# Spike counting for the last two row tiles spread over ScalarE, TensorE and two sums on VectorE

### What is the reference?

```python
h = layernorm(x) * (1 + ca) + sa
x = x + ga * causal_attention(h)
h = layernorm(x) * (1 + cb) + sb
y = square(relu(h @ W_fc.T)) @ W_proj.T
# five steps of a leaky neuron driven by the constant current y
mem = 0
for step in range(5):
    reset = (mem > 1)
    mem = 0.9 * mem + y - reset
    spikes += (mem > 1)
out = x + gb * spikes / 5
```

### Which lines change?

For tile 6 ScalarE takes, for each threshold, the sign of a multiple of y minus an odd-valued edge (plus or minus one, never zero), as five bf16 planes. TensorE adds the residual (through the identity) and half of each plane (through half the identity) in bank 0. VectorE adds 5/2 to the sum and multiplies by the gate in one instruction. Half the identity is made by ScalarE, and the five columns of edges by GpSimd, in the middle of the kernel. For tile 7 VectorE puts thresholds 0, 1 and 2 on `spikes` and 3 and 4 on a second tile, `upper`, taking turns; it then joins the two and multiplies by the gate.

```diff
+            def sum_signs(o):                       # TensorE, after down(7)
+                dst = bank("SUM", o)
+                pe.wait_ge(x1_step[o], 3)
+                claim("SUM", o)
+                mm(dst[:, 0:D], ident[:, :], spikes[:, o, :], start=True, stop=False)
+                pe.wait_ge(half_ready, 1)
+                for n in range(NUM_STEPS):
+                    pe.wait_ge(sign_step, n + 1)
+                    last = mm(dst[:, 0:D], half_ident[:, :], signs[:, n, :], start=False, stop=n == NUM_STEPS - 1)
+                last.then_inc(step_done, 1)
...
+            def halve_identity():                   # ScalarE, between split_wfc() and exponential(6)
+                act.wait_ge(const_step, 5)
+                fn(half_ident[:, :], ident[:, :], ACT.Copy, scale=0.5).then_inc(half_ready, 1)
+
+            def sign(n):
+                if n == 0:
+                    act.wait_ge(*done("DN", SIGNED))
+                    act.wait_ge(edges_ready, NUM_STEPS)
+                fn(signs[:, n, :], bank("DN", SIGNED)[:, 0:D], ACT.Sign, scale=edges[n][0], bias=edge_sb[:, n:n + 1])\
+                    .then_inc(sign_step, 1)
...
             store(3)
+            sign(0)
+            sign(1)
+            sign(2)
+            sign(3)
+            sign(4)
             store(6)
             store(7)
...
+            def gate_signed(o):                     # VectorE
+                dve.wait_ge(*done("SUM", o))
+                v.scalar_tensor_tensor(y_out[:, o, :], bank("SUM", o)[:, 0:D], NUM_STEPS / 2, gate_row[:, :], ALU.add, ALU.mult)\
+                    .then_inc(output_step[o], 1)
+
+            def lower_count(n):
...
+                v.scalar_tensor_tensor(spikes[:, o, :], bank("DN", o)[:, 0:D], thetas[n], spikes[:, o, :], ALU.is_gt, ALU.add)\
+                    .then_inc(output_step[o], 1)
+
+            def upper_count(n):
+                src = bank("DN", NO - 1)[:, 0:D]
+                if n == 3:
+                    v.tensor_scalar(upper[:, :], src, thetas[n], None, ALU.is_gt).then_inc(upper_step, 1)
+                else:
+                    dve.wait_ge(upper_step, 1)
+                    v.scalar_tensor_tensor(upper[:, :], src, thetas[n], upper[:, :], ALU.is_gt, ALU.add).then_inc(upper_step, 1)
+
+            def join_counts():
...
+                v.tensor_tensor(total[:, :], spikes[:, o, :], upper[:, :], ALU.add).then_inc(output_step[o], 1)
+
+            def gate_total():
...
+                v.tensor_tensor(y_out[:, o, :], total[:, :], gate_row[:, :], ALU.mult).then_inc(output_step[o], 1)
...
             threshold(5, 2)
-            threshold(6, 0)
             threshold(5, 3)
-            threshold(6, 1)
             threshold(5, 4)
-            threshold(7, 0)
-            threshold(6, 2)
-            threshold(7, 1)
-            threshold(6, 3)
-            threshold(7, 2)
-            threshold(6, 4)
-            threshold(7, 3)
-            gate_output(6)
-            threshold(7, 4)
-            gate_output(7)
+            lower_count(0)
+            upper_count(3)
+            lower_count(1)
+            upper_count(4)
+            lower_count(2)
+            gate_signed(6)
+            join_counts()
+            gate_total()
...
+            def sign_edges():                       # GpSimd, between split_wfc_low() and deviation2_shifted(0)
+                for n in range(NUM_STEPS):
+                    g.memset(edge_sb[:, n:n + 1], edges[n][1]).then_inc(edges_ready, 1)
```

More of the change, by code:

```diff
@@ L46, in spike_thresholds, with between @@
     return thetas
+def between(theta):
+    above = np.nextafter(np.float32(theta), np.float32(9))
+    for factor in range(1, 1 << 16, 2):
+        low, high = np.float32(factor) * np.float32(theta), np.float32(factor) * above
+        edge = np.nextafter(low, np.float32(np.inf))
+        if float(edge) < float(high) and factor * theta < float(edge) < factor * float(above):
+            return float(factor), -float(edge)
+    raise ValueError(theta)
 def build(nc, x, w_qk, w_mod_a, w_gate_v, w_mod_b, w_fc_t, w_proj_t, out):
@@ L102, in build @@
     FILL_BANK = 7
+    SIGNED = 6
+    edges = [between(theta) for theta in thetas]
     KEY_LOW_FROM_BANK = [3]
@@ L122, in build @@
         minus_half = sb("minus_half", [P, 2])
+        edge_sb, half_ident = sb("edge_sb", [P, NUM_STEPS]), sb("half_ident", [P, P], BF16)
         x_in = sb("x_in", [P, NT, D])
@@ L172, in build @@
         spikes = sb("spikes", [P, NT, D])
+        signs = sb("signs", [P, NUM_STEPS, D], BF16)
+        upper, total = sb("upper", [P, D]), sb("total", [P, D])
         y_out = sb("y_out", [P, NT, D])
@@ L208, in build @@
         output_step = sems("output_step", NO)
+        upper_step = sem("upper_step")
+        edges_ready, half_ready, sign_step = sem("edges_ready"), sem("half_ready"), sem("sign_step")
         block = ctx.enter_context(nc.Block())
@@ L305, in readers @@
                     return [(square_step[2 * i + rest[1]], 2 if rest in SQUARE_FROM_BANK else 1)]
+                if kind == "SUM":
+                    return [(output_step[i], 1)]
+                if i == SIGNED:
+                    return [(sign_step, NUM_STEPS)]
                 return [(output_step[i], NUM_STEPS)]
@@ L548, in _ @@
             down(7)
+            sum_signs(6)
         @block.scalar
@@ L563, in store @@
             def store(o):
-                act.wait_ge(output_step[o], NUM_STEPS + 1)
+                act.wait_ge(output_step[o], {SIGNED: 1, NO - 1: NUM_STEPS}.get(o, NUM_STEPS + 1))
                 act.dma_start(out_v[:, part_rows(o), :], y_out[:, part_rows(o), :]).then_inc(stored, 16)
@@ L707, in _ @@
             split_wfc()
+            halve_identity()
             exponential(6)
@@ L918, in gate_output @@
                 v.tensor_tensor(y_out[:, own, :], spikes[:, own, :], gate, ALU.mult).then_inc(output_step[o], 1)
+            def gate_signed(o):
[3 more added lines that the diff above has]
+            def lower_count(n):
+                o = NO - 1
+                if n == 0:
+                    dve.wait_ge(*done("DN", o))
+                    dve.wait_ge(x1_step[o], 3)
+                else:
+                    dve.wait_ge(output_step[o], n)
+                v.scalar_tensor_tensor(spikes[:, o, :], bank("DN", o)[:, 0:D], thetas[n], spikes[:, o, :], ALU.is_gt, ALU.add)\
[4 more added lines that the diff above has]
+                    v.tensor_scalar(upper[:, :], src, thetas[n], None, ALU.is_gt).then_inc(upper_step, 1)
+                else:
+                    dve.wait_ge(upper_step, 1)
+                    v.scalar_tensor_tensor(upper[:, :], src, thetas[n], upper[:, :], ALU.is_gt, ALU.add).then_inc(upper_step, 1)
+            def join_counts():
+                o = NO - 1
+                dve.wait_ge(output_step[o], 3)
+                dve.wait_ge(upper_step, 2)
+                v.tensor_tensor(total[:, :], spikes[:, o, :], upper[:, :], ALU.add).then_inc(output_step[o], 1)
+            def gate_total():
+                o = NO - 1
+                dve.wait_ge(output_step[o], 4)
+                v.tensor_tensor(y_out[:, o, :], total[:, :], gate_row[:, :], ALU.mult).then_inc(output_step[o], 1)
             statistics1(0)
@@ L1121, in _ @@
             split_wfc_low()
+            sign_edges()
             deviation2_shifted(0)
```

### What does the profiler show before the change?

How to read it: one execution, slowest core, us unless ns; L and a number is a source line. 1 busy time by engine, 2 the same in 40 slices (tenths; PEclk the granted TensorE clock), 3 DMA queues, 4 the chain that set the end, 5 groups by cost and what they waited for, 6 DMA issues and landing times.

```text
span 50.8 us, 1137 instructions; the slowest of 8 cores (50.1 to 50.8 us)
## 1 busy us (share of the span) xinstructions
PE 45.3 (89%) x345; PEld 41.7 (82%) x345; DVE 39.6 (78%) x157; ACT 30.5 (60%) x73; POOL 25.4 (50%) x50
## 2 busy tenths in 40 slices
PE   3996999999999999999999999999999999996000
PEld 3663469899999998899999999999999999995000
DVE  0005499999999999699997993988999099899940
ACT  0363679688968999979166677584357925800000
POOL 5800829791997000460084969530543892965100
PEclk9999999999999999999999999999999999999997
DMA  0399897100000000000000000000000000006141
GB/s 0 48 313 180 161 265 259 66 0 0 0 0 6 13 6 0 0 0 0 0 0 0 13 0 0 0 0 0 0 0 0 0 6 13 0 0 203 37 121 52
DMA packets 2598, 2.24 MB, mean 44 GB/s; under 512 B 288, under 2 KB 2336, under 8 KB 2592
## 3 DMA queue, kind: packets, MB, share of 16 engines
q1 hardware_dynamic: 1728, 1.57, 11.8%
q10 hardware_dynamic: 864, 0.59, 4.1%
HBM read 1.64 MB, written 0.52 MB: 43 GB/s over the span
## 4 chain that ended last, share of the span: by engine, by line
PE 79%; DVE 8%; DMA 8%; issue 1%
PE psum L440 16%; PE psum L473 11%; PE psum L265 9%; PE psum L267 9%; PE psum L266 9%; PE psum L429 8%; DMA qk_sb<-w_qk 8%; DVE spikes L911 7%; PE psum L323 4%; PE psum L404 4%; PE psum L387 3%; PE psum L448 2%; PE psum L329 2%; DVE y_out L918 1%; PE psum L336 1%
## 5 line engine op out<-in xcount | busy, mean ns | idle before, releaser
L911 DVE SCALAR_TENSOR_TENSOR spikes<-psum,spikes 128x128 f32<-128x128 f32 x40 | 8.9, 282 | 1.6 <-PE psum L473 1.3
L440 PE MATMUL psum<-values,probs_t 128*128 128x128 f32 x72 | 9.2, 275 | 0.0
L440 PEld LDWEIGHTS psum<-values,probs_t 128*128 128x128 f32 x72 | 8.6, 192 | 0.0
L473 PE MATMUL psum<-wproj_sb,act 128*128 128x128 f32 x64 | 7.6, 275 | 0.0
L473 PEld LDWEIGHTS psum<-wproj_sb,act 128*128 128x128 f32 x64 | 7.4, 192 | 0.0
L634 ACT ACTIVATE probs<-logits,neg_max 128x128 f32<-128x128 f32 (+7 forms) x8 | 6.2, 772 | 0.8 <-DVE neg_max L849 0.8
L663 ACT ACTIVATE relu<-psum 128x512 f32<-128x512 f32 x8 | 4.6, 597 | 3.3 <-PE psum L267 3.1
L849 DVE CUSTOM_DVE_ANT_0 logits<-psum,mask 128x128 f32<-128x128 f32 (+7 forms) x8 | 5.7, 734 | 0.0
L805 DVE BATCH_NORM_STATS2 stats<-x_in 128x6 f32<-128x128 f32 x8 | 1.9, 280 | 4.4 <-DMA x_in<-x 4.4
L265 PE MATMUL psum<-h_h,wfc_h 128*128 128x256 f32 x16 | 4.9, 304 | 0.0
L429 PE MATMUL psum<-ident,probs 128*128 128x128 f32 x36 | 4.7, 272 | 0.0
(11 more groups left out here) (119 smaller groups left out, 112.7 us busy)
## 6 DMA issues: line engine op xcount, KB each, us to landing
x_in<-x SPq DMA_DIRECT2D x4, 128.0 KB, 4.4
out<-y_out SPq DMA_DIRECT2D x5, 64.0 KB, 1.6
wfc_sb<-w_fc_t SPq DMA_DIRECT2D x1, 256.0 KB, 6.8
wproj_sb<-w_proj_t SPq DMA_DIRECT2D x1, 256.0 KB, 7.0
mod_b_sb<-w_mod_b SPq DMA_DIRECT2D x1, 192.0 KB, 6.7
out<-y_out ACTq DMA_DIRECT2D x3, 64.0 KB, 1.6
qk_sb<-w_qk ACTq DMA_DIRECT2D x1, 129.5 KB, 3.8
mod_a_sb<-w_mod_a ACTq DMA_DIRECT2D x1, 128.0 KB, 4.4
```

What stands on the lines that cost most here:

```text
L440: last = mm(dst[:, 0:D], probs_t[t][:, k, :], values[:, k, :], start=k == 0, stop=k == t)
L473: last = mm(dst[:, i * P:(i + 1) * P], act2[c][:, j, own], wproj_sb[:, j, :], start=j == 0, stop=j == NF - 1)
L911: v.scalar_tensor_tensor(spikes[:, own, :], src, thetas[n], spikes[:, own, :], ALU.is_gt, ALU.add)\
```

### How fast was the old version?

| What | us |
|---|---|
| Time, median of 3 runs | 53.26 (52.76 to 53.27) |
| The profiled execution's own time | 52.66 |
| Its span on the slowest core, core 5 | 50.8 |
| TensorE matmul busy | 45.3 (89%) |
| VectorE busy | 39.6 (78%) |
| ScalarE busy | 30.5 (60%) |
| GpSimd busy | 25.4 (50%) |

### Faster or slower?

Change in run time: -0.58%.

| What | us | ratio to the kernel before |
|---|---|---|
| Before, median | 53.27 | |
| Changed, median | 52.86 | 0.9942 (0.9914 to 0.9971) |
| Before, run again with the experiments, median | 52.68 | |
| Changed, run again with the experiments, median | 52.62 | 0.9947 (0.9909 to 0.9984) |

The change makes the kernel 0.6% faster: 0.0058 x 53.27 = 0.31 us, between 0.15 and 0.46. The ratios compare undisturbed runs alone, which is why they aren't the ratios of the medians.

What follows compares the result with a forecast made beforehand. VectorE's queue was taken to bound the kernel's end; its last gate would end 0.45 us earlier, with half the identity absorbed, so 53.26 - 0.45 = 52.8 us, range 52.3 to 53.5.

Steps and rivals of the forecast that it cites:

- VectorE sets the end: Kernel's end: VectorE works without a gap until 48.82 us, though tile 7's y is there at about 46.6; only a store follows.
- With the queue shorter VectorE waits for tile 7's y: After tile 7's last product: VectorE waits for y at 46.6 us rather than working off a backlog.
- The walk through VectorE's last eight instructions: VectorE's end, from tile 7's first comparison at 46.63 us to the last gate's end near 48.35: 0.45 us earlier than before.
- lower 1 at 46.95: Start in us of tile 7's second comparison on the first sum, with dependent instructions about 0.32 us apart.
- The sum is just in time, and each further 0.1 us is lost in full: Tile 6's gate on VectorE: sum there at about 47.5 us, gate due at 47.5; further delay is lost in full.
- The price of 48.0: Tile 6's gate on VectorE: if its sum comes only at 48.0 us, the whole gain is gone.
- A plane is 0.36 us, with a pitch of 0.27: ScalarE's five sign planes for tile 6: 278 ns plus 82 each, overlapping to a 0.27 us pitch, ending at 47.2 us.
- a table load goes in ahead of the planes: ScalarE before the planes: Sign not loaded, 1.28 us load, end 0.75 us later, time 54.0; chance of slower overall 0.18.
- Half the identity is absorbed: ScalarE between two exponentials: making it costs about 0.2 us, expected to be absorbed as TensorE's chain doesn't pass through them.

### Why the prediction came out right, and which of its terms was off

The prediction was 52.8 us, 0.45 us faster; measured were 52.86 us and a ratio of 0.9942 (0.9914 to 0.9971), that is 0.31 us. That the two times agree within 0.1 us is partly luck: measured again, the kernels took 52.68 and 52.62 us.

The main cause: VectorE was still working off comparisons when the last y came from TensorE, and the change moves tile 6's share of them to ScalarE and TensorE, which were idle or about to be. What was left behind tile 7's last product, up to the end of the last gate (the last stretch), fell from 2.24 to 1.84 us on every core. Two parts make up the 0.40 us. Tile 6 on planes with tile 7 left on one sum has a last stretch of 2.02 us, 0.22 less than before, and gave a ratio of 0.9959 (0.9935 to 0.9982). The two sums for tile 7 take off the other 0.18 us, but only when tile 6 is gone from VectorE's queue: with tile 6 still counted there they made the last stretch 2.44 us and the kernel slower, 1.0067 (1.0040 to 1.0094).

- "VectorE sets the end." It holds. TensorE's last product was done 2.24 us before the last gate's end; with the change it is 1.84 us, and the difference of 0.40 us is what the kernel gains in its traces. The interval of the measured 0.31 us, 0.15 to 0.46, has it inside.
- "With the queue shorter VectorE waits for tile 7's y." It holds: the chain of waits goes from that product to tile 7's first comparison with 0.02 us between.
- The walk through VectorE's last eight instructions is the term that was mis-sized: 1.72 us from tile 7's first start to the end, where the trace has 48.51 - 46.71 = 1.80. The step was "lower 1 at 46.95", tile 7's second comparison on the first sum, put 0.32 us after the first one, since a dependent instruction was priced at 0.32. But a comparison on the other sum stands between the two, and in these traces each start is at least 0.20 us behind the one before, dependent or not. So it starts 47.12 - 46.71 = 0.41 us after the first. The prediction had this pitch of about 0.2 us itself and didn't apply it; carried on, the slip put tile 6's gate 0.87 us after the first comparison, where it starts at 1.00. The join, put 0.25 us behind the gate where it takes 0.20, gave a little of that back. In a queue that takes turns between two sums the 0.20 us is the limit, and the dependence costs nothing; only the pair at the end (join, last gate) pays 0.31. Adding up eight instructions so gives 6 x 0.20 + 0.31 + 0.29 = 1.80, and the forecast gain would have been 0.39 us.
- "The sum is just in time, and each further 0.1 us is lost in full." The times of the parts were close: planes end 0.6 us after tile 7's y in both, the sum was forecast 0.9 us after it and ends 47.56 - 46.68 = 0.88 us after. As VectorE itself comes to the gate later than forecast (1.03 us after), there is 0.1 us to spare, so the first 0.1 us isn't lost. With three more sign instructions ahead of the five planes, which held them back by 0.77 us, the last gate moved by 0.68 us and the kernel became slower than before, 1.0050 (1.0035 to 1.0066): beyond the slack the statement is true. The price of 48.0 for a gate that loses the whole gain, 1.4 us after tile 7's last product, is borne out too: the late gate starts 47.89 - 46.18 = 1.71 us after it and loses 0.28 us more than the gain, which puts the limit at 1.43. With planes and sum left out, so that tile 6's gate had nothing to wait for, VectorE's last gate started at the same place, 1.52 us after tile 7's first comparison beside 1.51.
- "A plane is 0.36 us, with a pitch of 0.27." The trace has 0.371 us and (1.40 - 0.37) / 4 = 0.26 us. The Trainium skill (ScalarE: Activation LUTs, What ACT_TABLE_LOAD costs) puts an activation with a bias column at 280 ns + 0.833 ns an element, 387 ns here as an estimate, and the overlap of neighbours at 93 ns; the trace is a little below the first and, with an overlap of 0.371 - 0.257 = 0.114 us, a little above the second.
- That a table load goes in ahead of the planes was named as the way to a slower kernel, with 54.0 us. It didn't come: the trace has one table load in the whole kernel, as before.
- "Half the identity is absorbed." It holds: making it moves one exponential of ScalarE by 0.2 us, the next had 0.30 us of idle time ahead of it, and TensorE's part from the last score products to tile 7's last product takes 26.5 us with and without.

A time is that of the slowest of eight cores, and the cores of one execution differ by up to about 1 us, which blurs it. It also holds some 2 us that lie outside the span of the slowest core. The mean of the eight cores' spans, over the runs that the ratios rest on, leaves both out. Each row gives the difference to the kernel before in us; the last stretch is that of the trace:

| Kernel | by the ratio | last stretch | mean span |
|---|---|---|---|
| Changed | -0.28 | -0.40 | -0.38 |
| Tile 6 on planes, tile 7 on one sum | -0.22 | -0.22 | -0.23 |
| Two sums, tile 6 on VectorE | +0.35 | +0.20 | +0.19 |
| Changed, planes and sum left out | -0.09 | -0.40 | -0.41 |
| Changed, planes 0.77 us later | +0.26 | +0.28 | +0.16 |

The mean spans are good to about 0.1 us. They follow the last stretch in all rows but the last. So the two sums do show in the runs: with them the mean span is 50.05 us, without them 50.21. The kernel without planes and sum has 50.02 us, the same as the changed kernel within the noise. Its ratio, 0.9982 (0.9953 to 1.0011), falls short because of the part outside the span of the slowest core: on average 2.10 us, beside 1.87 in the kernel before and 2.01 in the changed one. Why that part differs stays open, and so does why the mean span with late planes rose by only 0.16 us, which makes the agreement of its 0.26 us with the last stretch in part luck.

### What carries over to other kernels?

When one engine ends the kernel with a backlog, count its instruction starts after the last input arrives. Moving work from there to idle engines pays as long as their result is back before the engine comes to it: here there was 0.1 us to spare, and 0.77 us of delay turned the gain into a loss. Splitting a chain of dependent instructions into two helped where the engine had nothing else to put between them (0.18 us off the last stretch), and cost the joining instruction where it had (0.20 us more). Price such a queue by both rules at once: each start at least one pitch after the one before, and at least one latency after the one it reads.

### What did the runs show of the hardware?

- VectorE's 128x128 instructions of this kernel's end last 0.28 us but start 0.20 us apart when they are independent, and 0.31 to 0.33 us apart when one reads the result of the one just ahead of it through a semaphore. The Trainium skill (VectorE: DVE Perf Modes, The DRAIN you can't avoid) tells of eight copies that took as long, 13.88 us, with a semaphore after each as with one after the last, so that the semaphore cost nothing extra. For the instructions here that holds where the result waited for is already there: the comparisons that take turns between two sums wait on semaphores too, and start 0.20 us apart. Where it isn't there yet, the wait costs 0.11 to 0.13 us each time, and for these the measurement decides.
- The bf16 128x128x128 matmuls of the sum take 0.22 us each in the trace and their weight loads 0.10 us. The last plane is in the sum 0.28 us after ScalarE's last sign ends (planes end at 45.88 + 1.40 = 47.28, the sum at 47.56).
